# A transformer kernel on eight cores: a new common order of steps, with fourteen in place of eight groups of extra TensorE products

**Profile.** One profiled execution on the slowest core, in us unless ns is written; L12 is line 12 of the kernel. 1 busy time (PEld: TensorE's weight loads), 2 busy tenths in 40 slices (PEclk: granted clock), 3 DMA queues, 4 the chain that ended last, 5 costly groups with the idle time before them and its releaser, 6 DMA issues.

```text
span 197.5 us, 4490 instructions; the slowest of 8 cores (193.1 to 197.5 us)
## 1 busy us (share of the span) xinstructions
PE 177.1 (90%) x1789; PEld 112.1 (57%) x1789; DVE 146.3 (74%) x291; ACT 103.2 (52%) x172; POOL 63.4 (32%) x106
## 2 busy tenths in 40 slices
PE   8974889987998999999999999969989999999980
PEld 6861343433334545445447455846867887887860
DVE  7799997799759469999976997836074875566733
ACT  2240048449449993648699668892416243325200
POOL 6188143450000650057673638605000012002001
PEclk9997555698559999999999999995799999999997
DMA  5521432401000032512200100000000000000010
GB/s 164 143 84 34 122 39 86 107 28 57 2 3 2 2 101 38 148 39 83 58 0 23 63 6 1 3 0 3 0 0 0 3 2 27 0 3 2 15 39 27
DMA packets 12079, 7.67 MB, mean 39 GB/s; under 512 B 1929, under 2 KB 11914, under 8 KB 12058
## 3 DMA queue, kind: packets, MB, share of 16 engines
q1 hardware_dynamic: 11770, 7.06, 13.7%
q10 hardware_dynamic: 288, 0.33, 0.5%
HBM read 3.65 MB, written 0.52 MB: 21 GB/s over the span
## 4 chain that ended last, share of the span: by engine, by line
PE 48%; DVE 22%; ACT 14%; issue 9%; DMA 3%; POOL 2%; POOLq 0%; SPq 0%; DVEq 0%; ACTq 0%
PE psum L541 11%; PE psum L724 10%; DVE mx L819 9%; PE psum L661 9%; ACT pt L511 6%; DVE mx L816 5%; PE psum L645 4%; PE psum L615 3%; PE psum L568 2%; ACT hid L527 2%; PE psum L546 2%; PE psum L619 2%; DMA qk<-mt 2%; PE psum L714 2%; PE psum L552 1%
## 5 line engine op out<-in xcount | busy, mean ns | idle before, releaser
L511 ACT ACTIVATE pt<-psum 128x1024 f32<-128x1024 f32 (+1 forms) x64 | 55.6, 915 | 11.7 <-PE psum L645 11.2
L816 DVE TENSOR_REDUCE mx<-psum 128x4 bf16<-128x1024 f32 x32 | 37.5, 1221 | 5.9 <-PE psum L615 5.7
L451 POOL TENSOR_TENSOR rstd<-ve,halfc 128x2 f32<-128x2 f32 (+1 forms) x12 | 9.8, 815 | 92.1 <-DVE ve L749 55.1
L661 PE MATMUL psum<-pt,v 128*32 128x256 f32 (+1 forms) x512 | 33.0, 388 | 0.5 <-DVE mx L819 0.4
L872 DVE TENSOR_TENSOR hid<-hid,psum 128x1024 f32<-128x1024 f32 x16 | 19.0, 1218 | 16.0 <-ACT hid L527 11.3
L724 PE MATMUL psum<-hid,w2s 128*128 128x256 f32 x128 | 30.8, 393 | 0.0
L615 PE MATMUL psum<-qk 31*128 31x256 f16 (+1 forms) x256 | 25.5, 290 | 5.5 <-DVE mx L816 3.5
L819 DVE TENSOR_REDUCE mx<-psum 128x6 bf16<-128x768 f32 x32 | 28.9, 953 | 1.3 <-PE psum L619 1.3
L445 POOL TENSOR_SCALAR_AFFINE_SELECT pt<-pt 128x512 f32<-128x512 f32 x32 | 20.8, 676 | 19.2 <-ACT pt L511 19.0
L724 PEld LDWEIGHTS psum<-hid,w2s 128*128 128x128 f32 x128 | 24.7, 199 | 3.4
L527 ACT ACTIVATE hid<-psum 128x1024 f32<-128x1024 f32 x16 | 16.2, 1025 | 19.1 <-PE psum L541 10.0
(11 more groups left out here) (109 smaller groups left out, 213.0 us busy)
## 6 DMA issues: line engine op xcount, KB each, us to landing
qk<-qs SPq DMA_DIRECT2D x24, 128.0 KB, 2.2
hid<-in_w SPq DMA_DIRECT2D x8, 128.0 KB, 3.1
w2s<-in_w SPq DMA_DIRECT2D x8, 128.0 KB, 2.7
xin<-in_x SPq DMA_DIRECT2D x4, 128.0 KB, 4.7
out<-z SPq DMA_DIRECT2D x4, 128.0 KB, 1.8
ropes<-in_rope SPq DMA_DIRECT2D x1, 256.0 KB, 3.6
pt<-in_w_a ACTq DMA_DIRECT2D x1, 192.0 KB, 3.6
pt<-in_w_b SPq DMA_DIRECT2D x1, 192.0 KB, 3.7
```

What stands on the lines that cost most here:

```text
L511: act.activation(pt[pt_at[at] % PT_SLOTS][:, :, 0:n], src, ACT.Exp, scale=SCALE).then_inc(a_free, 1)
L661: last = pe.matmul(ps[32 * j:32 * j + 32, start:T], v[u][:, kt, 2 * (J * (q // 2) + j) + q % 2, :], probs, start=kt == 0 and q % 2 == 0, s ...
L816: dve.tensor_reduce(mx[u][:, 1:3, heads], ps[:, :].rearrange("p (h t n) -> p t h n", t=TILES, h=2), AX.X, ALU.max).then_inc(d_free, 1)
```

**Old kernel.**

| | before |
|---|---|
| time, median of 3 runs | 199.28 us (199.10 to 199.41) |
| the profiled execution, its own time | 199.19 us |
| its span on core 0, the slowest | 197.5 us |
| spans of the other cores | 193.1 to 194.4 us |
| granted TensorE clock, core 0 / others | 0.898 / 0.919 to 0.930 |
| TensorE busy on core 0 | 177.1 us (90%) |
| VectorE busy | 146.3 us (74%) |
| ScalarE busy | 103.2 us (52%) |
| GpSimd busy | 63.4 us (32%) |

**Task.**

```python
# x: (32, 256, 128) f32
x = layernorm(x + attn(x))                    # layer A: 16 heads of 8, rope, softmax over all 256 keys
# layer B: causal attention on a weighted layernorm, then a mixture of 8 experts, 2 chosen for each token
def attn(x):
    qkv = x @ qkv_w.T + qkv_b
    q, k = rope(q), rope(k)
    a = softmax(q @ k.T * HD ** -0.5)
    return (a @ v) @ proj_w.T + proj_b
def block(x):
    x = x + causal_attention(layernorm(x) * ln1_w)
    xn = layernorm(x) * ln2_w
    probs = softmax(xn @ router_w)
    rw, sel = top_k(probs, 2)
    rw = rw / rw.sum(-1)
    h = gelu(einsum('nc,ecf->enf', xn, w1))   # all 8 experts, F = 256
    y = einsum('enf,efc->nec', h, w2)
    return x + (take(y, sel) * rw).sum(1)
x = layernorm(x + block(x))
```

**Modification.** The list of steps is new. `W busy` stands in it fourteen times instead of eight: before, seven groups came ahead of `A v 0` and one in layer B; after, groups 0 to 2 stand in the start, 3 to 9 between the maxima of layer A, 10 to 12 in layer B and 13 behind the last step. Projections of units 0 to 3 come in another order (`A v` of all four units ahead of the first `max`), the GpSimd steps `vals`, `xpb` and `split` come in another order, the load of the masks stands after `A pack 0` and the last load of w2 in the mixture of experts. The tile `gate` has a buffer for each unit. No step but `W busy` is added or left out.

```diff
--- before.py
+++ after.py
@@ -38,41 +38,41 @@
 
 
 ORDER = """
-W busy 0 | A in 0 | W busy 1 | W busy 2 | W busy 3 | W load 0 | A pack 0 | W load 1 | W split 0 | W split 1 | W vals 0
-A qk 0 0 | A qk 0 1 | W busy 4 | W busy 5 | A split 0 | A in 1 | A in 2 | A pack 1 | W busy 6 | W split 2 | A in 3
-A v 0 | W bias 0 | A v 1 | A qk 1 0 | A qk 1 1 | A max 0 0 | A max 0 1 | A max 0 2 | W vals 1 | W vals 2 | A max 0 3
-A max 0 4 | W load 2 | W load 3 | A max 0 5 | A max 0 6 | A qk 2 0 | A max 0 7 | A max 1 0 | A qk 2 1 | A mt 0 0
-A mt 0 1 | A v 2 | A max 1 1 | A v 3 | A max 1 2 | A exp 0 0 | A exp 0 1 | A max 1 3 | A pack 2 | A exp 0 2
-A exp 0 3 | A xpb 0 | A max 1 4 | A qk 3 0 | A exp 0 4 | W load 4 | W load 5 | A max 1 5 | A max 1 6 | A exp 0 5
-A qk 3 1 | A pv 0 0 | A exp 0 6 | A max 1 7 | A max 2 0 | A pv 0 1 | A exp 0 7 | A max 2 1 | A max 2 2 | A mt 1 0
-A max 2 3 | A pv 0 2 | A split 1 | A pv 0 3 | A max 2 4 | A exp 1 0 | A exp 1 1 | A max 2 5 | A max 2 6 | A pack 3
-A exp 1 2 | A exp 1 3 | A ut 0 | A exp 1 4 | A max 2 7 | A exp 1 5 | A max 3 0 | A max 3 1 | W vals 3 | A split 2
-A split 3 | A pv 1 0 | A mt 2 0 | A exp 1 6 | A max 3 2 | A pv 1 1 | A max 3 3 | A xpb 1 | A ot 0 | A exp 1 7
-A max 3 4 | A pv 1 2 | A exp 2 0 | A max 3 5 | A pv 1 3 | A max 3 6 | A exp 2 1 | A max 3 7 | A exp 2 2 | A exp 2 3
-A ut 1 | A proj 0 | A exp 2 4 | A exp 2 5 | A pv 2 0 | A mt 3 0 | B pack 0 | A exp 2 6 | A exp 2 7 | A pv 2 1
-A pv 2 2 | A ot 1 | W load 6 | A z 0 | A xpb 2 | B in 0 | A exp 3 0 | B pack 1 | A exp 3 1 | A proj 1 | B qk 0
-W load 7 | A z 1 | A pv 2 3 | A exp 3 2 | A exp 3 3 | A exp 3 4 | A pv 3 0 | A ut 2 | B in 1 | A pv 3 1 | B max 0 0
-B max 0 1 | B max 0 2 | B v 0 | B max 0 3 | B max 0 4 | B qk 1 | B v 1 | A ot 2 | W load 8 | B max 0 5 | B max 0 6
-A exp 3 5 | B max 0 7 | A proj 2 | A exp 3 6 | A exp 3 7 | A pv 3 2 | B mt 0 0 | B max 1 0 | B max 1 1 | B max 1 2
-B pack 2 | A pv 3 3 | B exp 0 0 | A z 2 | B max 1 3 | B exp 0 1 | A ut 3 | B in 2 | B max 1 4 | B exp 0 2 | A xpb 3
-B max 1 5 | A ot 3 | B qk 2 | B exp 0 3 | B max 1 6 | B pv 0 0 | B exp 0 4 | B max 1 7 | A proj 3 | B exp 0 5
-B pv 0 1 | B mt 1 0 | B v 2 | B exp 0 6 | B exp 0 7 | B max 2 0 | B max 2 1 | B max 2 2 | B exp 1 0 | B max 2 3
-B max 2 4 | B pv 0 2 | B exp 1 1 | B exp 1 2 | B pv 0 3 | A z 3 | B max 2 5 | W load 9 | B exp 1 3 | B max 2 6
-B exp 1 4 | B in 3 | B exp 1 5 | B pv 1 0 | B exp 1 6 | B max 2 7 | B exp 1 7 | B qk 3 | B ut 0 | B mt 2 0 | W split 3
-B pv 1 1 | B pv 1 2 | B pv 1 3 | B ot 0 | W busy 7 | B exp 2 0 | B exp 2 1 | B exp 2 2 | B exp 2 3 | B ut 1 | B v 3
-B max 3 0 | B max 3 1 | B pack 3 | B max 3 2 | B max 3 3 | B max 3 4 | B pv 2 0 | B pv 2 1 | B exp 2 4 | B proj 0
-B mt 3 0 | B exp 2 5 | B exp 2 6 | B max 3 5 | B max 3 6 | B exp 2 7 | B max 3 7 | B ot 1 | B exp 3 0 | B exp 3 1
-B z 0 | B pv 2 2 | B mt 3 1 | B proj 1 | M in 0 | B exp 3 2 | B exp 3 3 | B pv 2 3 | B pv 3 0 | M rank 0 | M logits 0
-B exp 3 4 | B exp 3 5 | M tanh 0 | M up 0 0 | B ut 2 | M up 0 1 | M up 0 2 | B ot 2 | B z 1 | M turn 0 | B pv 3 1
-B pv 3 2 | M route 0 | B exp 3 6 | M gate 0 0 | B exp 3 7 | M gate 0 1 | B proj 2 | M gate 0 2 | M gate 0 3 | M in 1
-M up 0 3 | M down 0 0 | M down 0 1 | M down 0 2 | M logits 1 | B z 2 | M in 2 | M down 0 3 | M tanh 1 | M logits 2
-M up 1 0 | M rank 1 | M up 1 1 | M route 1 | B pv 3 3 | M turn 1 | M up 1 2 | M rank 2 | B ut 3 | M gate 1 0
-M gate 1 1 | M gate 1 2 | M gate 1 3 | M up 1 3 | M proj 0 | M tanh 2 | M down 1 0 | B ot 3 | M down 1 1 | M route 2
-M up 2 0 | M end 0 | M down 1 2 | M up 2 1 | B proj 3 | M turn 2 | M down 1 3 | M gate 2 0 | M gate 2 1 | M gate 2 2
-B z 3 | M gate 2 3 | M up 2 2 | M up 2 3 | M down 2 0 | M down 2 1 | M in 3 | M rank 3 | M down 2 2 | M logits 3
-M up 3 0 | M tanh 3 | M proj 1 | M down 2 3 | M up 3 1 | M turn 3 | M route 3 | M proj 2 | M up 3 2 | M gate 3 0
-M gate 3 1 | M gate 3 2 | M end 1 | M gate 3 3 | M up 3 3 | M end 2 | M down 3 0 | M down 3 1 | M down 3 2
-M down 3 3 | M proj 3 | M end 3
+A pack 0 | W vals 0 | W busy 0 | W load 0 | W vals 1 | A split 0 | A in 0 | W vals 2 | W split 0 | W split 1
+W vals 3 | W busy 1 | A qk 0 0 | A in 1 | W load 1 | A qk 0 1 | A qk 1 0 | A xpb 0 | A v 0 | A v 1 | A in 2 | W busy 2
+W bias 0 | A split 1 | W split 2 | A in 3 | A v 2 | A split 2 | A split 3 | A qk 1 1 | A v 3 | A pack 1 | A max 0 0
+A max 0 1 | A max 0 2 | A max 0 3 | A max 0 4 | A max 0 5 | A max 0 6 | A qk 2 0 | A mt 0 0 | A max 0 7 | A qk 2 1
+W busy 3 | A max 1 0 | W load 2 | W busy 4 | A exp 0 0 | A max 1 1 | A exp 0 1 | A max 1 2 | W busy 5 | A exp 0 2
+A max 1 3 | W load 3 | W busy 6 | A max 1 4 | A mt 0 1 | A exp 0 3 | A max 1 5 | W busy 7 | A pack 2 | A max 1 6
+A pv 0 0 | A exp 0 4 | A max 1 7 | A qk 3 0 | A exp 0 5 | A exp 0 6 | A xpb 1 | A max 2 0 | A pv 0 1 | A mt 1 0
+A max 2 1 | A qk 3 1 | A exp 0 7 | A max 2 2 | A pv 0 2 | A exp 1 0 | A max 2 3 | A pv 0 3 | A exp 1 1 | A max 2 4
+A max 2 5 | W load 4 | A exp 1 2 | A exp 1 3 | A ut 0 | W busy 8 | A exp 1 4 | A pack 3 | A max 2 6 | A exp 1 5
+A pv 1 0 | A max 2 7 | A exp 1 6 | A ot 0 | A max 3 0 | W load 5 | A pv 1 1 | A mt 2 0 | A max 3 1 | A exp 1 7
+A max 3 2 | W busy 9 | A max 3 3 | A proj 0 | A exp 2 0 | A exp 2 1 | A pv 1 2 | A exp 2 2 | A max 3 4 | A pv 1 3
+A max 3 5 | A exp 2 3 | A exp 2 4 | A ut 1 | A z 0 | A exp 2 5 | A max 3 6 | A pv 2 0 | A exp 2 6 | A max 3 7
+W load 6 | W load 7 | B in 0 | A pv 2 1 | A mt 3 0 | B pack 0 | A ot 1 | W load 8 | B qk 0 | A proj 1 | A exp 2 7
+B v 0 | A exp 3 0 | A pv 2 2 | A exp 3 1 | A exp 3 2 | A pv 2 3 | A z 1 | A exp 3 3 | B max 0 0 | B max 0 1 | B in 1
+A ut 2 | A exp 3 4 | B max 0 2 | B pack 1 | B max 0 3 | A xpb 2 | B qk 1 | B max 0 4 | B max 0 5 | A ot 2 | B max 0 6
+A pv 3 0 | A pv 3 1 | A exp 3 5 | A xpb 3 | B max 0 7 | A exp 3 6 | B max 1 0 | A proj 2 | B max 1 1 | B mt 0 0
+A exp 3 7 | B max 1 2 | A pv 3 2 | B pack 2 | A pv 3 3 | B exp 0 0 | A z 2 | B max 1 3 | B exp 0 1 | B max 1 4
+B in 2 | B v 1 | B exp 0 2 | B max 1 5 | B exp 0 3 | B qk 2 | B exp 0 4 | B exp 0 5 | B max 1 6 | B pv 0 0 | B pv 0 1
+A ut 3 | B exp 0 6 | B exp 0 7 | B max 1 7 | B pv 0 2 | B max 2 0 | B mt 1 0 | B max 2 1 | A ot 3 | B v 2 | B max 2 2
+B max 2 3 | A proj 3 | B exp 1 0 | B pv 0 3 | B exp 1 1 | B max 2 4 | B exp 1 2 | B max 2 5 | B max 2 6 | W busy 10
+B exp 1 3 | B exp 1 4 | B pv 1 0 | B exp 1 5 | A z 3 | B max 2 7 | B in 3 | B exp 1 6 | B ut 0 | B exp 1 7 | B mt 2 0
+B qk 3 | W busy 11 | W split 3 | W busy 12 | B pv 1 1 | B pv 1 2 | B pv 1 3 | B ot 0 | B exp 2 0 | B exp 2 1
+B exp 2 2 | B max 3 0 | B max 3 1 | B v 3 | B pack 3 | B exp 2 3 | B max 3 2 | B ut 1 | B exp 2 4 | B max 3 3
+B pv 2 0 | B exp 2 5 | B max 3 4 | B ot 1 | B max 3 5 | B mt 3 0 | B proj 0 | B pv 2 1 | B exp 2 6 | B exp 2 7
+B max 3 6 | B max 3 7 | B exp 3 0 | B exp 3 1 | B pv 2 2 | B mt 3 1 | B pv 2 3 | B z 0 | B exp 3 2 | B exp 3 3
+B ut 2 | B proj 1 | M in 0 | B exp 3 4 | B exp 3 5 | B pv 3 0 | M rank 0 | B pv 3 1 | B z 1 | M route 0 | B exp 3 6
+B exp 3 7 | M logits 0 | M up 0 0 | B ot 2 | M tanh 0 | M up 0 1 | M up 0 2 | B proj 2 | B pv 3 2 | M turn 0
+B pv 3 3 | M gate 0 0 | M gate 0 1 | B z 2 | M gate 0 2 | M gate 0 3 | M up 0 3 | M down 0 0 | M in 1 | M down 0 1
+M in 2 | W load 9 | M down 0 2 | M rank 1 | M logits 1 | M rank 2 | M route 1 | M route 2 | M tanh 1 | M logits 2
+M up 1 0 | B ut 3 | M up 1 1 | M tanh 2 | M up 1 2 | M down 0 3 | M turn 1 | M turn 2 | B ot 3 | M up 1 3 | M gate 1 0
+M gate 1 1 | M gate 1 2 | M up 2 0 | M down 1 0 | M down 1 1 | B proj 3 | M down 1 2 | M gate 1 3 | M gate 2 0
+M gate 2 1 | M gate 2 2 | M up 2 1 | M up 2 2 | M down 1 3 | M down 2 0 | M up 2 3 | B z 3 | M gate 2 3 | M down 2 1
+M down 2 2 | M in 3 | M rank 3 | M down 2 3 | M logits 3 | M tanh 3 | M up 3 0 | M route 3 | M proj 0 | M up 3 1
+M proj 1 | M turn 3 | M up 3 2 | M gate 3 0 | M gate 3 1 | M gate 3 2 | M gate 3 3 | M up 3 3 | M end 0 | M end 1
+M down 3 0 | M down 3 1 | M proj 2 | M down 3 2 | M down 3 3 | M end 2 | M proj 3 | M end 3 | W busy 13
 """
 
 
@@ -245,7 +245,7 @@
         total = sb("total", [P, TILES])
         fall = each("fall", [P, TILES, E])
         share = each("share", [P, TILES, E])
-        gate = sb("gate", [P, TILES, E])
+        gate = each("gate", [P, TILES, E])
         gates = each("gates", [P, TILES, 2, E], f16)
         gates_t = each("gates_t", [2 * E, T], f16)
 
@@ -860,9 +860,9 @@
                 if step == "route":
 
                     dve.wait_ge(shared_out, u + 1)
-                    link(dve.scalar_tensor_tensor(gate[:, :, :], share[u][:, :, :], 1.0, rank[u][:, :, :], ALU.add, ALU.mult))
-                    link(dve.tensor_copy(gates[u][:, :, 0, :], gate[:, :, :]))
-                    dve.tensor_tensor(gates[u][:, :, 1, :], gate[:, :, :], gates[u][:, :, 0, :], ALU.subtract).then_inc(gates_made, 1)
+                    link(dve.scalar_tensor_tensor(gate[u][:, :, :], share[u][:, :, :], 1.0, rank[u][:, :, :], ALU.add, ALU.mult))
```

(2 more changed lines are left out.)

**Estimate beforehand.** The prediction took VectorE to bound layer A's score maxima and TensorE wherever its clock is low. It summed 199.28 - 3.0 (layer A clock) - 1.4 (clock around 130 us) + 0.7 (extra products) = 195.6 us, range 192.3 to 200.0.

**Effect.** The edit saved 1.4% of the run time.

| | before | after |
|---|---|---|
| median of 15 runs | 198.06 us (197.37 to 199.67) | 196.30 us (193.82 to 198.74) |
| ratio of the times | | 0.986, 95% interval 0.982 to 0.990 |
| the profiled execution, its own time | 199.19 us | 196.40 us |
| span of the slowest core | 197.5 us (core 0) | 194.7 us (core 4) |
| spans of the others | 193.1 to 194.4 us | 188.5 to 192.8 us |

The account below looks back on a forecast made before the run.

Parts of the forecast that it names:

- The sum: Whole kernel: 199.28 us less credits of 3.0 and 1.4 us, plus a charge of 0.7 us, giving 195.6 us.
- The step on the clock around 130 us: Around 130 us: 8.73 us of TensorE work at clock 0.67 would take 5.85 at full clock; 1.4 of 2.9 us credited.
- The step on layer A's clock: Layer A: the clock returns earlier and does not fall again near 50 us; 3.0 us credited.
- charge of 0.7 us: Six added groups, 4.4 us of TensorE work at full clock, mostly fill waits for VectorE; 0.7 us reaches the path.
- half of VectorE's idle time in the low stretches: Three low-clock stretches, 20 to 40 and 50 to 60 us: VectorE idles 6.0 us; half, 3.0 us, credited as gain.
- The rival: First 12 us: fewer products, earlier clock fall, five groups at low clock, about 3 us lost: 202 us; chance of slower 0.22.

**Why the time was near and its explanation only in part right.**

The prediction said 195.6 us, faster; measured were 196.3 us and a ratio of 0.986. That the time is so near is in part luck. The forecast gain was 3.7 us; the measured one is 1.8 us between the medians (198.06 to 196.30) and 2.7 us by the ratio. The sum started from 199.28 us, the median of three runs, which is 1.2 us above the median of 15. The account of where the time would come from was not right either. It credited 3.0 us to an earlier return of the clock in layer A and 1.4 us to the low clock around 130 us, and charged 0.7 us for the extra products. In the traces the slowest core gains nothing in the first 110 us, which hold layer A and the first part of layer B: all of its gain, and more, comes from behind them.

**The main cause.** TensorE waits less in the mixture of experts and, on five cores, no longer runs at the low clock there: the part of the kernel from about 110 us on became 6.4 us shorter on the slowest core, while the part ahead of it became 3.6 us longer. The mark between the parts is the step `W split 3`, which splits the weights of the first product of the experts (line 783 on VectorE, at 108 us or so). Both lists hold the same steps of layers A and B ahead of this step and the same ones behind it; only a load of weights (`W load 9`) and the extra products moved across. TensorE has about the same products left at that moment too (on core 3, 654 still to start before and 662 after, without the extra ones), so the end of the step is a fair mark on every core. These are the rows of VectorE's timeline, the first of core 0 before, the slowest core then:

```profile
108.34 2.47 DVE L783 SCALAR_TENSOR_TENSOR w1s<-hid,ln2s,w1s 128x1024 f16<-128x1024 f32 x2
```

the second of core 4 after, the slowest core now:

```profile
111.93 2.47 DVE L783 SCALAR_TENSOR_TENSOR w1s<-hid,ln2s,w1s 128x1024 f16<-128x1024 f32 x2
```

Start plus duration gives the end of the step, and the span of the core less that end gives the rest:

| | split ends | from there to the end of the span |
|---|---|---|
| before, core 0 (clock low for 6.8 us in the rest) | 110.8 us | 86.7 us |
| before, cores 1, 2, 4, 7 (low for 3.4 us in the rest) | 108.5 to 109.4 us | 85.0 to 85.2 us |
| before, cores 3, 5, 6 (full clock until about 190 us) | 109.7 to 110.4 us | 83.4 to 83.5 us |
| after, all eight cores | 108.2 to 114.4 us | 80.3 to 80.5 us |

The low clock in the last 5 us of a span, which every core has in both kernels, is left out of this table.

From slowest core to slowest core the first part became 3.6 us longer (114.4 against 110.8) and the second 6.4 us shorter (80.3 against 86.7): 2.8 us less in all, 197.5 to 194.7. The second part's 6.4 us divide by the table: 3.1 us are there on cores whose clock was full (83.4 to 80.3), and about 3.3 us more (86.7 against 83.4) go with core 0's low clock of 6.8 us, which no core has any more after.

**What the second part spared.** ScalarE's timeline of core 3 before, whose clock was full there:

```profile
125.92 1.28 ACT L527 ACT_TABLE_LOAD   x1
127.21 2.85 ACT L527 ACTIVATE hid<-psum 128x1024 f32<-128x1024 f32 x3
...
130.85 1.28 ACT L511 ACT_TABLE_LOAD   x1
132.14 1.51 ACT L511 ACTIVATE pt<-psum 128x768 f32<-128x768 f32 x2
...
137.10 1.28 ACT L527 ACT_TABLE_LOAD   x1 [2.70 <-PE psum L724]
138.39 1.02 ACT L527 ACTIVATE hid<-psum 128x1024 f32<-128x1024 f32 x1
```

and the same core after:

```profile
122.86 1.51 ACT L511 ACTIVATE pt<-psum 128x768 f32<-128x768 f32 x2
124.24 0.20 ACT L518 ACTIVATE lg<-psum 128x16 f32<-128x16 f32 x1
124.46 1.28 ACT L527 ACT_TABLE_LOAD   x1
125.76 1.02 ACT L527 ACTIVATE hid<-psum 128x1024 f32<-128x1024 f32 x1
```

Before, three Gelu activations (L527) ran ahead of the last two exponentials (L511) of layer B, and each change of function loaded a table for 1.28 us. After, all exponentials are done first, and two of the three loads are gone. The Trainium skill, in "ScalarE: Activation LUTs", section "Table sets: the hidden batching unit", has the rule to batch activations by table set; its section "What ACT_TABLE_LOAD costs" gives about 1283 ns for the load itself, and this trace agrees with 1.28 us. It counts 2.66 us for a whole change of set, with a drain; here the next activation starts right behind the load (125.92 + 1.28 = 127.20, next at 127.21 us), so these changes cost 1.3 us each.

The wait reached TensorE. Core 3 from 130 to 150 us, before:

```profile
130.00:150.00 20.00, 17.77 (x154) 14.14 (x146) 10.99 (x33) 11.14 (x20) 2.68 (x4) 1.00 0.00 1
```

and after:

```profile
130.00:150.00 20.00, 20.00 (x151) 16.86 (x149) 13.75 (x33) 6.45 (x15) 0.84 (x2) 1.00 0.01 2
```

TensorE idled 20.00 - 17.77 = 2.23 us before and does not idle after, at full clock both times. In the trace before, the longest of TensorE's waits in this stretch names the exponential that had to stand behind the table load (engine, line waited for: us in total, times, longest); a second, of 0.8 us, names VectorE's L789 behind the load at 137.10 us:

```profile
PEld psum L714 <- ACT pt L511: 1.3, 1, 1.3
...
PE psum L714 <- ACT pt L511: 1.1, 1, 1.1
...
PE psum L541 <- DVE xs L789: 0.8, 1, 0.8
```

Over the whole part behind the split core 3 became 3.3 us shorter (83.5 to 80.3). Its TensorE idles 8.9 us there before and, the last group of extra products not counted as work, 6.5 us after: 2.4 us less, nearly all of it the 2.2 us above. The needed products keep it busy for 0.9 us less (74.6 to 73.7 us, both at full clock); which step gave that stays open.

That the two table loads are the cause of the idle time fits, but the steps of the mixture of experts were reordered too (the routing of unit 2 beside that of unit 1, the steps `M in 1` and `M in 2` in another place, a `gate` buffer for each unit), and the shares were not separated.

**The step on the clock around 130 us was right in kind and too small.** The prediction credited 1.4 us there. On the slowest core before, the low clock went with about 3.3 us in the second part (86.7 against 83.4), and the prediction left out TensorE's idle time, though TensorE was busy only 8.73 of 10 us from 130 to 140 us. That idle time is the mechanism that its sum lacks: cores whose clock was full all along gained 3.1 us here as well.

Ahead of the fall on core 0 TensorE had waited: it was busy 7.28 of the 9 us from 125 to 134 us, and the clock fell at 133.5 us. After, it is busy all of the time from 130 to 150 us on cores 3 and 4, and from 130 us the clock stays at 2.4 GHz until about 186 us on every core. The Trainium skill, in "TensorE: Matmul & The Clock Gate", section "Part 1: The HAM clock gate", says that activity of TensorE releases the throttle; that the fall is gone where the waits are gone agrees with it. The waits alone do not decide it: core 3 before was busy 7.29 of the same 9 us and kept its clock. Why five cores fell and three did not stays open.

**The step on layer A's clock was right in what happens and wrong in what it brings.** The prediction said that the clock would return early and not fall near 50 us, and credited 3.0 us. The clock returned early, and near 50 us it no longer falls on any core; on cores 0 and 5 it falls at about 40 us instead, for 3.4 us. It was low from 17.4 to 37.9 us on core 0 before and for 20.5 us on every core, and then again for 3.4 to 10.2 us near 50 us; after, it is low for 6.8 to 13.6 us in all up to 50 us. But the split of the weights ends no earlier on most cores: 108.5 to 110.8 us before and 108.2 to 114.4 us after, medians 109.5 and 110.3 us.

Two things took the gain: the extra products and new waits. Core 3 has no further fall after, and of all cores its first part gained most, 2.2 us. Groups of its TensorE in the first 107 us, before (line, count | busy us, mean ns | idle before):

```profile
L661 PE MATMUL psum<-pt,v 128*32 128x256 f32 (+1 forms) x384 | 25.5, 393 | 0.4 <-DVE mx L819 0.2
L615 PE MATMUL psum<-qk 31*128 31x256 f16 x224 | 22.1, 289 | 6.6 <-DVE mx L816 3.2 <-DVE rot L798 1.1 <-ACT pt L511 1.0
...
L568 PE MATMUL psum<-const-bfloat16-1.0 128*128 128x256 bf16 x42 | 6.4, 308 | 0.0
```

and after:

```profile
L661 PE MATMUL psum<-pt,v 128*32 128x256 f32 (+1 forms) x384 | 23.0, 366 | 0.3 <-POOL pt L445 0.3
L615 PE MATMUL psum<-qk 31*128 31x256 f16 x224 | 20.5, 265 | 5.8 <-DVE mx L816 2.5 <-DMA qk<-qs 2.2 <-ACT pt L511 1.0
...
L568 PE MATMUL psum<-const-bfloat16-1.0 128*128 128x256 bf16 x78 | 12.1, 299 | 0.2 <-DVE mx L819 0.2
```

The same 384 products with the values take 2.5 us less and the same 224 score products 1.6 us less, which goes with the higher clock. The extra products, 78 in place of 42, take 5.7 us more. TensorE as a whole is busy 94.96 us of the 107 before and 94.70 after: the extra products have used up what the clock gave. From 55 to 100 us it is busy for 41.90 us of the 45 before and 41.53 after, so there is little idle time there to hide them in. VectorE does run ahead at first: on core 3 it is busy 9.47 us of the 12 from 28 to 40 us before and 11.52 after.

On the other cores new waits come on top. Core 1, also without a further fall, reaches the end of the split after 109.4 us before and 109.1 us after: TensorE is busy 1.7 us less (97.7 to 95.9) and idle 1.5 us more (11.7 to 13.2), with 4.1 us of waits for the DMA that brings `qk` where it was 1.4 us. The step of the prediction that failed is thus the credit of 3.0 us with its charge of 0.7 us. It took half of VectorE's idle time in the low stretches for time that the end of the kernel would gain; TensorE's own busy time, with 5.7 us more of extra products in it, was the limit of what could land. How the time would stand without these groups no run tells.

**What the prediction did not see: a new fall of the clock.** On core 4 after, the clock is low from 72.2 to 82.4 us. This is the stretch ahead of it, the fall, and what follows (start and end, length, then busy PE, PEld, DVE, ACT, POOL, granted clock, DMA share, GB/s):

```profile
55.00:72.00 17.00, 15.18 (x198) 7.47 (x196) 11.93 (x29) 14.59 (x22) 6.67 (x8) 1.00 0.24 66
72.00:83.00 11.00, 11.00 (x84) 4.65 (x84) 6.82 (x10) 2.49 (x6) 0.00 (x0) 0.53 0.12 37
83.00:100.00 17.00, 16.73 (x233) 9.06 (x232) 14.67 (x28) 12.14 (x22) 7.58 (x11) 1.00 0.08 26
```

and core 3 of the same execution, where the clock stays up:

```profile
72.00:83.00 11.00, 9.58 (x136) 4.57 (x134) 9.38 (x20) 4.94 (x8) 1.03 (x1) 1.00 0.12 38
```

Core 4 gets 84 products done in these 11 us and core 3 gets 136. Core 4 reaches the end of the split 6.2 us later (114.4 against 108.2) and the end of its span 6.2 us later too (194.7 against 188.5), so what it loses ahead of the split is not regained. The same LayerNorm step of VectorE (L749) starts at 54.31 us on core 3 and at 56.91 us on core 4, so 2.6 us of this came earlier; the other 3.6 us came with the 10.2 us at half clock. Only core 4 (10.2 us) and core 7 (3.4 us) fell there in this execution. Core 4's TensorE idled 1.82 us of the 17 ahead of the fall and core 3's 1.36 us, which does not by itself tell why one fell and the other did not; that stays open.

**The rival** (fewer extra products in the first 12 us, an earlier fall of the clock, 202 us) came true in its first half on some cores: on cores 2, 4 and 6 the clock falls at about 14 us, returns at 17.5 us and falls again at about 21 us. It is back at 26 to 28 us on every core, and the time did not rise. The first two groups among the maxima start at 24.4 to 27.6 us, so they stand where the clock returned; but on core 0 the first starts 0.3 us ahead of the return, and that the groups rather than the new order brought the clock back was not shown.

**What to carry to other kernels.**

Before extra products are added to hold the clock, add up TensorE's busy time over the whole stretch that they are to speed up: where TensorE has little idle time left, a higher clock may do no more than pay for the extra products. Look first for the places where TensorE idles at full clock; here it idled 2.2 us in the 20 us in which exponentials and Gelus were interleaved, and five of eight cores lost the clock there as well. With a metric of the slowest core, read the falls of the clock core by core: in the execution profiled after, the slowest core is the one with the long fall. And where a forecast is a difference, compare it with the measured difference: a base that is off by 1.2 us can make a time look better forecast than it was.

**What the runs showed of the hardware.**

- The granted clock of a core was at one of its two levels at any time, 2.4 or 1.2 GHz, and its low stretches differ between cores that run the same program on the same shapes: on core 4 after 10.2 us from 72 us on, on core 3 none there.
- All eight cores took 80.3 to 80.5 us from the weight split to the end once no core lost its clock ahead of the last products, with starts of that part spread over 6.2 us. The spread of the cores' spans in this execution thus came almost wholly from the first part.
- The times after spread over 193.82 to 198.74 us, those before over 197.37 to 199.67 us, and the slowest core was not the same one in each execution after. Longer times go with a lower clock of the slowest core: its mean clock was 0.927 to 0.944 in the five executions after of 198.15 to 198.74 us and 0.949 to 0.972 in the five below 196 us. Where in the kernel the clock fell in them was not recorded.
